# Four conditional residual layers on eight batches: second linear layer moved ahead of the attention pooling, softmax and joint layer of a batch in one step

## The edit

The layer L2, its residual and W1 become one product: x1 is multiplied, token-major, by [W2 + identity | W1], which gives the values v for pooling and the inputs of the tanh in one pass. Pooling then acts on v and directly gives x3 (the input of the adapter), feature-major. The up bias enters through an extra column of x3 and through the shift of x3, so that y is accumulated in PSUM on top of the transposed x3, and the statistics and the normalisation read y from there. Differences under exponentials become the bias operand of the ScalarE instruction. All steps are unrolled; loads have a buffer for each batch. In step b, batch b passes scores, softmax and the transposes of its probabilities, and batch b-1 pooling, adapter, statistics and normalisation.

```diff
+    w1_each = np.broadcast_to(a["W1"][None], (a["W2"].shape[0],) + a["W1"].shape)
...
+            def token_block(b, s):
...
                 for k in range(CH):
+                    mm = nc.tensor.matmul(ps_v[:, s * 512:s * 512 + V_COLS], x1_fm[b][:, k, s * P:(s + 1) * P],
+                                          wt_sb[b][:, k * V_COLS:(k + 1) * V_COLS], start=(k == 0), stop=(k == CH - 1))
+                mm.then_inc(v_done, 1)
...
+            l0(0)
+            for b in range(BATCHES + 1):
+                A, B = b < BATCHES, 0 <= b - 1
+                if A:
+                    token_block(b, 0)
+                if B:
+                    pool(b - 1)
+                if A:
+                    token_block(b, 1)
+                if B:
+                    adapter_down(b - 1)
+                    x3_to_tm(b - 1)
+                if A:
+                    score_rows(b)
+                if b + 1 < BATCHES:
+                    l0(b + 1)
+                if B:
+                    adapter_up(b - 1)
+                if A:
+                    key_sum_rows(b)
+                    transpose_probs(b)
...
-                nc.vector.tensor_tensor(dkey[p][:, :], nbmax[p][:, :], nscore[p][:, :], ALU.subtract).then_inc(dkey_ready, 1)
...
-                nc.vector.tensor_tensor(dother[p][:, :], nmax[p][:, :], nbmax_o[p][:, :], ALU.subtract).then_inc(dother_ready, 1)
...
+            def x3_half(b, m):
...
                 for j in range(TB):
...
+                    nc.vector.tensor_scalar(spread[b][:, m, j * P:(j + 1) * P], pw_t[b][:, TB + j, 0:P], pooled[m][:, 1 - j, P:P + 1],
+                                            shift[b][:, m:m + 1], ALU.mult, ALU.add).then_inc(spread_ready, 1)
+                dve.wait_ge(spread_ready, TB * CH * b + TB * (m + 1))
+                nc.vector.tensor_tensor(x3_fm[b][:, m, 0:SEQ].rearrange("p (j n) -> p j n", j=TB), pooled[m][:, :, 0:P],
+                                        spread[b][:, m, :].rearrange("p (j n) -> p j n", j=TB), ALU.add).then_inc(x3fm_ready, 1)
...
-                nc.vector.tensor_tensor(x3bu[p][:, :, :], x3_tm[p][:, :, :], row_of(rows_sb[p], BU), ALU.add).then_inc(x3bu_ready, 1)
...
-                nc.vector.tensor_tensor(y_tm[p][:, s, :], banks[s], x3bu[p][:, s, :], ALU.add).then_inc(y_ready, 1)
...
+                nc.vector.tensor_tensor(zbias[b][:, :], wt_sb[b][:, BD:BD + 1], down[:, SEQ:SEQ + 1], ALU.subtract).then_inc(zbias_ready, 1)
...
+            for b in range(BATCHES + 1):
+                A, B = b < BATCHES, 0 <= b - 1
+                if B:
+                    x3_half(b - 1, 0)
+                    x3_half(b - 1, 1)
+                if A:
+                    score_bias(b)
+                if B:
+                    bottleneck_bias(b - 1)
+                if A:
+                    score_sums(b)
+                    block_maxima(b)
+                    row_maxima(b, 0)
+                    row_maxima(b, 1)
+                if b + 1 < BATCHES:
+                    x1(b + 1)
+                if A:
+                    row_sums(b)
+                    normalise_probs(b)
+                if B:
+                    y_stats(b - 1)
+                    y_mean_var(b - 1)
+                if 0 <= b - 1 < LAST:
+                    y_shift(b - 1)
...
+                if A:
+                    score_tanh(b)
+                if B:
+                    bottleneck_relu(b - 1)
+                    copy_x3(b - 1)
+                if A:
+                    copy_v(b)
+                    key_exps(b)
+                    row_exps(b, 0)
+                    row_exps(b, 1)
+                    other_exps(b)
+                    copy_probs(b)
+                if 0 <= b - 1 < LAST:
+                    y_normalise(b - 1)
```

More of the change, by code:

```diff
@@ L37 @@
 AX = mybir.AxisListType
+SP_ENGINE = (mybir.EngineType.SP,)
+POOL_ENGINE = (mybir.EngineType.Pool,)
 P = 128
@@ L45 @@
 NTYPES = 3
+NPROFILES = 8
 ROW = CH * DIM
 W0_COLS = ROW + CH
[L48 to L51, removed]
+V_COLS = DIM + ATT
+B2 = CH * V_COLS
+W2_COLS = B2 + CH
+WD = W2_COLS
+WU = WD + CH * BOT
+BD = WU + DIM
+BU = BD + 1
+W3_COLS = CH * BOT + DIM + 1 + CH
+WT_COLS = W2_COLS + W3_COLS
+DIAG = V_COLS + P
 MASK_COLS = P + 2 * TB
+FLAG, RCOUNT = P, P + TB
 MASKED = 1e30
@@ L63, in sb, with each, bank @@
             return ctx.enter_context(nc.sbuf_tensor(name, shape, dt))
[L65 to L69, removed]
+        def each(name, shape, n=BATCHES):
+            made = [sb(f"{name}{i}", shape) for i in range(n)]
+            return [made[b % n] for b in range(BATCHES)]
+        def bank(name, n=1):
+            return ctx.enter_context(nc.psum_tensor(name, [P, 512 * n], F32))
         def sem(name):
@@ L134, in build @@
-        out_tm = pair("out_tm", [P, TB, DIM])
+        table = sb("table", [NPROFILES, 3 * DIM])
+        table_dram = nc.dram_tensor("table_dram", (NPROFILES, 2 * DIM), F32, kind="Internal").ap()
+        x0_fm = each("x0_fm", [P, CH, SEQ])
+        w0_sb = each("w0_sb", [P, W0_COLS])
+        wt_sb = each("wt_sb", [P, WT_COLS])
+        gc_sb = each("gc_sb", [P, 2 * DIM])
+        mask_b = each("mask_b", [P, MASK_COLS])
+        x1_fm = each("x1_fm", [P, CH, SEQ], 2)
+        v_tm = each("v_tm", [P, TB, DIM], 3)
@@ new lines, in build @@
+        pre = each("pre", [P, TB, ATT], 2)
+        attv = each("attv", [P, TB, ATT], 2)
+        nscore = each("nscore", [P, TB])
+        nbmax = each("nbmax", [P, TB])
+        nbmax_o = each("nbmax_o", [P, TB])
+        nmasked = each("nmasked", [P, TB, P], 2)
+        nmax = each("nmax", [P, TB])
+        prob = each("prob", [P, TB, P], 2)
+        psum_row = each("psum_row", [P, TB])
+        wother = each("wother", [P, TB])
+        rowsum = each("rowsum", [P, TB])
+        rsum = each("rsum", [P, TB])
@@ new lines, in build @@
+        rdenom = each("rdenom", [P, TB])
+        wother_n = each("wother_n", [P, TB])
+        prob_n = each("prob_n", [P, TB, P], 2)
+        pw_t = each("pw_t", [P, 2 * TB, P + 4], 3)
+        shift = each("shift", [P, CH])
+        spread = each("spread", [P, CH, SEQ], 2)
+        x3_fm = each("x3_fm", [P, CH, SEQ + 1], 3)
+        zbias = each("zbias", [P, 1])
+        z_fm = each("z_fm", [P, SEQ], 2)
+        x3_tm = each("x3_tm", [P, TB, DIM], 2)
+        x3c = each("x3c", [P, TB, DIM], 2)
@@ L135, in build @@
+        stats = each("stats", [P, TB, 6])
+        meanvar = each("meanvar", [P, TB, 2])
+        veps = each("veps", [P, TB])
+        rstd = each("rstd", [P, TB])
+        nmean = each("nmean", [P, TB])
+        n_tm = each("n_tm", [P, TB, DIM], 2)
+        scaled = each("scaled", [P, TB, DIM], 2)
+        out_tm = each("out_tm", [P, TB, DIM], 3)
         centred = sb("centred", [P, TB, DIM])
+        out_last = sb("out_last", [P, TB, DIM])
         ps_l0 = bank("ps_l0")
-        ps_x1 = bank("ps_x1")
@@ L166, in build @@
[L166 to L174, removed]
+        ps_v = bank("ps_v", 2)
+        ps_sd = bank("ps_sd")
@@ new lines, in build @@
+        ps_t = bank("ps_t")
+        ps_p = [bank("ps_p0"), bank("ps_p1")]
+        ps_y = bank("ps_y")
+        l0_half = [ps_l0[:, m * SEQ:(m + 1) * SEQ] for m in range(CH)]
+        v_blocks = ps_v[:, :].rearrange("p (s n) -> p s n", s=TB)
+        att = v_blocks[:, :, V_COLS:V_COLS + ATT]
+        scores = ps_sd[:, 0:SEQ]
+        down = ps_sd[:, 0:SEQ + 1]
+        pooled = [x[:, 0:TB * (P + 1)].rearrange("p (j n) -> p j n", j=TB) for x in ps_p]
+        key_sums = ps_p[0][:, TB * (P + 1):TB * (P + 1) + TB]
@@ L176, in build @@
+        ids_in = sem("ids_in")
+        b1_in = sem("b1_in")
+        v_in = sem("v_in")
+        rows_in = sem("rows_in")
+        x0_in = [sem(f"x0_in{b}") for b in range(BATCHES)]
+        w0_in = [sem(f"w0_in{b}") for b in range(BATCHES)]
+        w2_in = [sem(f"w2_in{b}") for b in range(BATCHES)]
+        w3_in = [sem(f"w3_in{b}") for b in range(BATCHES)]
+        gc_in = [sem(f"gc_in{b}") for b in range(BATCHES)]
+        stored = [sem(f"stored{i}") for i in range(3)]
         gp_own = sem("gp_own")
@@ L269, in whole_before, with all_of, rows_of @@
[L269 to L275, removed]
-        HEAD = [batch(0, b) for b in range(3)]
-        TAIL = [batch(0, b) for b in range(BATCHES - 3, BATCHES)]
+        def all_of(b, per_batch=1):
+            return (b + 1) * per_batch
+        def rows_of(table, field, first, last, n, engine):
+            _, values = nc.values_load_multi_w_load_instructions(table[0:1, field * BATCHES + first:field * BATCHES + last],
+                                                                 engines=engine, min_val=0, max_val=n - 1)
+            return values
@@ L351, in _ @@
-            run(sp, step)
-            t5, t6, t7 = TAIL
-            load_w3(t7)
-            i = row(ids_sb, t7[0], 3, w3.shape[0])
-            sp.dma_start(rows_last[:, :], rows[bass.ds(i, 1), :].to_broadcast([P, ROWS_COLS])).then_inc(rows_last_in, 16)
-            store(t5)
-            def store_block(X, s, ready, count):
```

(194 more changed lines are left out.)

814 lines of the change are left out of this document (146 added, 668 removed).

## What the kernel has to compute

```python
x = x + (einsum('bsd,bdh->bsh', x, W0[ids0]) + b0[ids0])                  # L0
a = tanh(x @ W1 + b1); score = a @ v                                      # L1
p = softmax(where(mask[type], score[:, None, :], -1e30))                  # 256 x 256 per batch
x = x + einsum('bjl,bld->bjd', p, x) / count[..., None]
x = x + (einsum('bnh,boh->bno', x, W2[ids2]) + b2[ids2])                  # L2
z = relu(x @ Wd[ids3] + bd[ids3])                                         # L3
y = x + z @ Wu[ids3] + bu[ids3]
x = x + layernorm(y) * g[ids3] + b[ids3]
```

## The kernel as it stood

| | |
|---|---|
| median of 3 timed runs | 102.07 us (100.86 to 103.28) |
| span of the profiled execution | 101.8 us |
| TensorE busy (matmul) | 85.2 us, 84% |
| VectorE busy | 79.3 us, 78% |
| ScalarE busy | 37.5 us, 37% |
| GpSimd busy | 36.9 us, 36% |
| chain that ended last, by engine | VectorE 38%, TensorE 33%, SyncE queue 10%, issue 9% |
| DMA moved | 13.88 MB, mean 136 GB/s |

### Profiler output for the unedited kernel

How to read it: one execution, slowest core, us unless ns; L and a number is a source line. 1 busy time by engine, 2 the same in 40 slices (tenths; PEclk the granted TensorE clock), 3 DMA queues, 4 the chain that set the end, 5 groups by cost and what they waited for, 6 DMA issues and landing times.

```text
span 101.8 us, 1998 instructions
## 1 busy us (share of the span) xinstructions
PE 85.2 (84%) x468; PEld 69.9 (69%) x468; DVE 79.3 (78%) x317; ACT 37.5 (37%) x111; POOL 36.9 (36%) x58
## 2 busy tenths in 40 slices
PE   4939929999999999989996999899879747986940
PEld 3627629986877889878875898787668624864620
DVE  0003745449799999999999999999999899498980
ACT  0500342304531456247504763455346523901400
POOL 7220010000240030773193309713921392288570
PEclk9999995569999999999999999999999999999998
DMA  2583443352623764088606850884356018602014
GB/s 47 119 302 100 103 103 103 103 181 77 170 59 94 221 226 121 0 232 267 184 19 238 245 168 12 282 255 125 92 177 195 0 77 241 177 21 110 0 52 155
DMA packets 7642, 13.88 MB, mean 136 GB/s; under 512 B 1106, under 2 KB 1746, under 8 KB 7634
## 3 DMA queue, kind: packets, MB, share of 16 engines
q1 hardware_dynamic: 6048, 11.56, 37.7%
q10 hardware_dynamic: 1586, 2.23, 7.0%
HBM read 11.69 MB, written 2.10 MB: 135 GB/s over the span
## 4 chain that ended last, share of the span: by engine, by line
DVE 38%; PE 33%; SPq 10%; issue 9%; DMA 3%; POOL 2%; ACT 1%; POOLq 1%; DVEq 1%
SPq L286 8%; DVE x_fm L653 6%; PE ps_du L459 5%; PE ps_t L402 5%; DVE x3bu L669 4%; DVE dkey L603 4%; PE ps_pl L437 4%; PE ps_l L383 3%; DVE x_fm L661 3%; DVE nmasked L609 3%; PE ps_x L393 3%; DMA w_third<-w_dram 3%; DVE y_tm L677 2%; DVE nbmax_o L600 2%; PE ps_x L469 2%
## 5 line engine op out<-in xcount | busy, mean ns | idle before, releaser
L1010 POOL TENSOR_TENSOR scaled<-n_tm,rows_sb 128x512 f32<-128x512 f32 x6 | 7.6, 1271 | 19.9 <-ACT n_tm L894 19.9
L383 PE MATMUL ps_l<-x_fm,w_sb 128*128 128x256 f32 x44 | 11.4, 383 | 1.8 <-DMA w_sb<-w_dram 1.7
L459 PE MATMUL ps_du<-x_fm,w_sb 128*128 128x256 f32 x32 | 9.1, 404 | 4.2 <-DVE x_fm L661 4.2
L568 DVE SCALAR_TENSOR_TENSOR x_fm<-ps_l,w_sb,x_fm 128x256 f32<-128x256 f32 x11 | 5.2, 475 | 8.3 <-PE ps_l L383 8.3
L997 POOL TENSOR_TENSOR rstd<-veps,half_neg 128x2 f32<-128x2 f32 x8 | 5.8, 724 | 15.6 <-DVE veps L695 15.5
L991 POOL COPY mask_b<-masks 128x132 f32 x8 | 2.4, 296 | 21.9 <-DVE nmax L609 18.3
L383 PEld LDWEIGHTS ps_l<-x_fm,w_sb 128*128 128x128 f32 x44 | 7.9, 190 | 3.5 <-issue 2.7
L448 PE MATMUL ps_pl<-x_fm,w_sb 128*128 128x256 f32 x32 | 9.7, 386 | 0.1
L1004 POOL TENSOR_TENSOR x3b<-x_tm,rows_sb 128x512 f32<-128x512 f32 x7 | 8.9, 1272 | 2.0 <-ACT x_tm L887 2.0
L448 PE MATMUL ps_x<-x_fm,w_sb 128*128 128x256 f32 x32 | 9.5, 379 | 0.0
L459 PEld LDWEIGHTS ps_du<-x_fm,w_sb 128*128 128x128 f32 x32 | 5.2, 188 | 5.8 <-issue 3.4
(11 more groups left out here) (111 smaller groups left out, 206.0 us busy)
## 6 DMA issues: line engine op xcount, KB each, us to landing
w_sb<-w_dram SPq DMA_DIRECT2D x15, 257.0 KB, 3.1
rows_sb<-rows_dram SPq DMA_DIRECT2D x7, 384.0 KB, 3.7
w_sb<-w_dram SPq DMA_DIRECT2D x8, 256.5 KB, 3.0
x_fm<-xT_dram ACTq DMA_DIRECT2D x7, 256.0 KB, 3.4
out_dram<-out_tm SPq DMA_DIRECT2D x6, 256.0 KB, 3.3
out_dram<-out_tm SPq DMA_DIRECT2D x4, 128.0 KB, 1.8
rows_last<-rows_dram SPq DMA_DIRECT2D x1, 384.0 KB, 4.6
w_third<-w_dram SPq DMA_DIRECT2D x1, 257.0 KB, 2.6
```

The lines of the kernel that those rows point to most:

```text
L383: mm = nc.tensor.matmul(banks[m], w0b[:, k * DIM + m * P:k * DIM + (m + 1) * P], x0[:, k, :], start=(k == 0), stop=(k == CH - 1))
L459: mm = nc.tensor.matmul(down, w3_sb[p][:, k * BOT:(k + 1) * BOT], x3_fm[p][:, k, :], start=(k == 0), stop=(k == CH - 1))
L1010: nc.gpsimd.tensor_tensor(scaled[p][:, :, :], n_tm[p][:, :, :], row_of(rows_sb[p], G), ALU.mult).then_inc(scaled_ready, 1)
```

## On the chip

The kernel now needs 17.8% more time.

| | before | after |
|---|---|---|
| median of 6 timed runs | 102.07 us | 119.31 us (119.07 to 121.22) |
| ratio to before, 95% interval | | 1.178 (1.166 to 1.190) |
| span of the profiled execution | 101.8 us | 118.9 us |

The page of the kernel after: busy time of each engine, granted TensorE clock in 40 slices, shares of the chain.

A forecast was written before the change was run, and what follows sets the result against it. VectorE bounds the kernel before; after, the loop of one batch's softmax inside one step does. First probabilities at 21.5 us, 7 steps of 9.7 = 67.9, and 11 us to the end: 100.4, called 100.5 us, range 94 to 107.

The forecast's parts named there:

- to the first copied probabilities: Start of the kernel: first probabilities ready at about 21.5 us, an estimate.
- seven steps: Steady part: 7 steps of 9.7 us, 67.9 us; each step 9.0 us of summed spans plus 0.7 us of VectorE waiting.
- to the end: End of the kernel: 11 us from the last pooling to the end, an estimate.
- the loop of one batch's softmax: Steady part: one batch's softmax inside one step now sets the step; its spans of like instructions sum to 9.0 us.
- copied probabilities to x3 ready: In each step: pooling and x3 2.3 us, plus 0.7 us of VectorE standing still for the inverse deviation.
- x3 to the row maxima of the next batch: In each step: score layer, tanh and sums 1.35 us; score rows and maxima 1.85 us.
- exponentials: In each step: two row exponentials (394 ns each and an accumulator read) with the key and other ones, 1.35 us.
- row sums and normalising: In each step, after the exponentials: sums and normalising take 1.3 us.
- transposes and copy: Last part of the softmax in each step: transposes and copy take 0.85 us.
- wait for the inverse deviation: End of each step: VectorE stands still until GpSimd delivers it, as the shift precedes the next x3; 0.7 us more.
- The step before: Kernel before, steady part: same down projection at 44.31 and, three batches later, 74.64 us, so 10.1 us a batch.
- The slower way that was named: In-order waits of VectorE and ScalarE add up: step 10.8 us, time 108 us; slower by over 2% given 0.29.

## Review

### Why the prediction was wrong

The forecast was 100.5 us (94 to 107), the measured time 119.31 us, 18% slower than before. The forecast was a sum of three terms: the time to the first copied probabilities, seven steps, and the time to the end. In the profiled executions, read from the end of the first copy and the end of the last, they are:

| term | before | forecast | measured |
|---|---|---|---|
| to the first copied probabilities | 20.0 | 21.5 | 27.0 |
| seven steps | 67.5 | 7 x 9.7 = 67.9 | 77.9 |
| to the end | 14.3 | 11 | 14.0 |

1. **What was right.** VectorE bounded the kernel before (busy 19.4 of 20 us), and the change takes work off it (79.3 to 66.0 us in all; forecast 7.2 us a batch, measured 8.04 a step; durations summed there are a quarter above wall time, 24.5 us in 19.4, not a fifth). What bounds the kernel then is no engine's work but a loop of waits through all engines: with 1.3 us more of VectorE and 1.4 us more of TensorE work in every step, the step stayed at 11.07 us. The prediction called it the loop of one batch's softmax; in the trace it also passes the adapter and the statistics of the batch before.

2. **The main cause, and the step of the prediction that failed: the price of that loop, 7 x 9.7 forecast, 77.9 us measured (+10.0 of the 18.5 us by which the sum was short).** The mechanism was named, its size was wrong. In the parts in which it was added up, forecast and measured over one step of 11.07 us:

| part | forecast | measured |
|---|---|---|
| copied probabilities to x3 ready | 3.0 | 3.66 |
| x3 to the row maxima of the next batch | 3.2 | 3.55 |
| exponentials | 1.35 | 1.02 |
| row sums and normalising, with the wait for the key sums | 1.3 | 1.72 |
| transposes and copy | 0.85 | 1.12 |

The spans of like instructions were added, with too little for the queues they stand in. VectorE waits 0.60 us for the down projection of another batch before it goes on with the scores, and 0.88 us for the score rows, which themselves wait 0.41 us for the relu of that other batch (both use the same columns of PSUM); the key sums stand behind L0 and the up projection. The wait for the inverse deviation from GpSimd was named and priced well (0.7 us, 0.81 measured), but it was added behind the copy and the pooling; in the trace it runs beside them, and x3 starts (61.84 us) as soon as the shift that needs the deviation is done (61.79). And two of the four spread instructions of x3 take 0.54 us each, not 0.31.

That the order of the instructions and not their work sets the step was shown by changing it alone: with the softmax spread over two steps again, the shift of the layernorm moved behind the first half of the next x3, and pooling and L0 moved up in TensorE's queue, the same instructions took 9.65 us a step and the kernel 108.0 us, in spite of a tenth step. The softmax and the shift gave 0.5 us a step of that (10.60), the two moves in TensorE's queue 0.95. These moves were not tried with the softmax in one step, so how much the joining alone costs stays open.

3. **The start, 21.5 forecast, 27.0 measured (+5.5).** Nothing in the prediction reckons with a slow TensorE. It stood still for 1.9 and 3.2 us ahead of its first two products, and the first three took about twice as long as later (3.75 us for eight L0 instructions that take 1.89). With 19 idle products in these gaps all three took half as long, the first copy came 3.7 us earlier and the kernel took 116.7 us, 2.6 us less (its end got 1.0 us longer); with W2 of batch 0 loaded early as well, 3.1 us earlier again, and 114.3 us. The second part is the price of the joined score layer: it needs W2 and an addition by GpSimd, where the old one needed W1 alone and began at 8.74 us, not 14.04.

4. **The end, 11 forecast, 14.0 measured (+3.0).** It is no part of the loss (14.3 us before), but nothing was given for a shorter one. TensorE has a granted clock of 0.50 there and the up projection takes 2.05 us in place of 1.03.

5. **The comparison.** The step before was read as 10.1 us, from three passes of a projection in the chain. The steps alternate between about 10.5 and 9.3 us and the three passes hold two of the long ones; over four steps in the middle it is 9.89 us, and the seven together take 67.5 us. So in the terms of the sum the steps held no gain and the start a loss of 1.5 us: the work taken off VectorE entered nowhere, and the whole gain of 1.6 us that was forecast stood in the end, 11 us for 14.3. With the end as before, the same sum is 103.7 against 101.8 us and points to slower. The slower way that was named (a step of 10.8, 108 us) came nearest, and was still too short by the start and the end.

### What to carry to other kernels

Work taken off the bounding engine pays only until the dependency loop of one iteration is longer than that engine's work; count that loop queue by queue, with everything that stands ahead of each instruction, before counting what is saved. Splitting one iteration's chain over two steps costs a step at the ends and gives an in-order engine something to do while the others answer. When the first product of a kernel is made to need more inputs, the start moves by the latest of them. And write the kernel before in the terms of the forecast: a gain that stands in a term without a reason is then seen.

### What the hardware showed beyond that

The pace of TensorE changed by a factor of two, and more work made the kernel shorter. In the start its products took twice as long as later, although the granted clock in the profile reads 1.00 there. The kernel with the softmax over two steps has the same instructions up to the token-major product, which takes the same 4.63 us (at 13.81 us), and its page, in slices of 2.75 us, reads 0.5 from 8 to 19 us:
```profile
PEclk9995555999999999999999999999999999999995
```
So the slow pace is that of the lower level, 1.2 GHz, and the reading of 1.00 in the kernel after does not show it. The idle products show that the pace rises when the gaps are filled; that a gap of this length brings the slow pace each time is not shown. In the kernel before, after 1.67 us of rest, the same eight L0 instructions ran at full pace, in two groups:
```profile
6.90 1.10 PE L383 MATMUL ps_l<-x_fm,w_sb 128*128 128x256 f32 x4 [1.67 <-DMA w_sb<-w_dram]
...
7.84 1.03 PE L383 MATMUL ps_du<-x_fm,w_sb 128*128 128x256 f32 x4
```
and in the kernel with the softmax over two steps they took 2.40 us after 2.10 us of rest, where the kernel after has 3.75 us after 1.88. Each of these is read from one execution.

At the end the profile of the kernel after does show the lower level:
```profile
104.40:118.90 14.50, 7.28 (x20) 4.73 (x20) 6.01 (x21) 2.58 (x5) 5.69 (x8) 0.52 0.11 37
```
with the up projection at half pace,
```profile
111.55 2.05 PE L356 MATMUL ps_y<-wt_sb,z_fm 128*128 128x256 f32 x4 [0.77 <-ACT x_tm L551]
```
and the kernel with more work in each step:
```profile
103.40:116.00 12.60, 4.50 (x22) 3.12 (x22) 6.88 (x23) 2.50 (x5) 5.59 (x8) 0.85 0.12 42
```
After steps with 10.08 us of TensorE work in 11.07 the end ran mostly at the upper level (0.85) and took 12.8 us from the last copy, against 14.6 after steps with 8.64 us, nearly all at the lower level, 1.2 GHz (0.52). The first step of the kernel with more work was shorter as well, 10.5 us from copy to copy at 1.00 against 11.6 at 0.85; the two stretches make up the 2.8 us between the two profiled executions (118.9 and 116.1 us), one of each kernel. The Trainium skill, page "TensorE: Matmul & The Clock Gate", section "What's actually happening", says that the array's clock is gated by how busy it has been; these two ends agree with it.

VectorE instructions became longer while GpSimd worked, timeline of the kernel after:
```profile
61.84 0.61 DVE L445 TENSOR_SCALAR spread<-pw_t,ps_p,shift 128x128 f32<-128x128 f32 x2
...
62.49 1.41 POOL L649 TENSOR_TENSOR scaled<-n_tm,gc_sb 128x256 f32<-128x256 f32 x2 [0.87 <-ACT n_tm L556]
...
62.83 1.16 DVE L445 TENSOR_SCALAR spread<-pw_t,ps_p,shift 128x128 f32<-128x128 f32 x2
```
The first pair takes 0.61 us, the second, with GpSimd's product under way, 1.16. With the softmax over two steps and pooling moved up the second pair ran before that product began and took 0.61, and it was two other instructions of VectorE that stretched (wother_n 0.65 us in place of 0.16, the pair of prob_n up to 1.27 in place of 0.61). A part of the saving that was counted on was of this kind: the key and other differences, taken as 681 and 628 ns, last 0.16 us each in the kernel before at 12.74 and 13.47 us, while GpSimd stands still. The Trainium skill, page "SBUF — State Buffer", section "Who interferes with whom", says that the two engines share a port pair that one holds for a whole instruction; the spans agree, and which instruction pays depends on the order.
